# Setup of a fused adaLN block: order of two matrix loads, a matrix loaded in two halves, smaller modulation blocks and another dealing of attention steps

### What is the reference?

```python
mod = (silu(c) @ wmod).reshape(8, 6, 1, -1)
sa, ca, ga, sb, cb, gb = (mod[:, i] for i in range(6))   # ga, gb: sign kept, magnitude at least 0.25
h = layernorm(x) * (1 + ca) + sa
q, k, v = split(h @ W_qkv + b_qkv)
scores = (q @ k.T / scale) * band_mask(span=256)          # no softmax
x = x + ga * layernorm(scores @ v)
h = layernorm(x) * (1 + cb) + sb
# four experts, top-2 routing per token, all four computed
e0 = silu(h @ w1) * (h @ w3) @ w2
e1 = gelu(((h @ me_eq_w + be) @ me_wv + bv) @ me_wo @ c1w + ...) @ me_c2w
syn = h @ ce_syn_w + bs
e2 = two layernorms and an MLP on  syn + (syn @ ce_wv + ..) @ ce_wo + ..   , then gen_w
e3 = gelu(h @ ml_w1) @ ml_w2
x = x + gb * top2_mix(e0, e1, e2, e3)
```

### What does the change do?

The load of mwv moves from before the first block of m2 to between its two blocks. mwo is no longer named ahead: it is first named where it is used, so its load stands in the queue behind all of eqT and the modulation weights of columns 24 to 40. synL comes as two halves of 512 columns, each with its own semaphore. modulation(24, 40) becomes two calls of 8 columns, one between the blocks of e1t and one behind them; modulation(16, 24) moves behind both blocks of m2. The attention of both tiles is one chain of 96 steps: block 0 of m2 follows the modulation at once and takes steps 9 to 14 inside it, and m1 takes 38 steps, two behind each of six of its groups.

```diff
@@ -74,6 +74,7 @@
 SLOTS = {"wmod": 24, "qT": 4, "cwo": 4, "eqT": 4, "c1": 8, "wv": 4, "w1": 16, "w3": 16,
          "w2": 16, "c2": 8, "f1": 8, "f2": 8, "gen": 4, "ml1": 16, "ml2": 16}
 FUSED = {"m0": 4, "m1": 8, "m2": 4}
+PARTS = {"kT": 4, "synL": 2}
 WHOLE = ("kT", "cwv", "synL", "mwv", "mwo")
@@ -90,7 +91,8 @@
     for nm, n in SLOTS.items():
         dt_in(nm, [n, 128, SLOT])
     for nm in WHOLE:
-        dt_in(nm, [4, 128, SLOT] if nm == "kT" else [128, 8192])
+        n = PARTS.get(nm, 1)
+        dt_in(nm, [n, 128, 8192 // n] if n > 1 else [128, 8192])
     router_in = dt_in("router", [128, 32])
     rb_in = dt_in("rb", [1, 4])
     lb_in = dt_in("lb", [1, 4])
@@ -161,8 +163,8 @@
         names = ["mm", "act", "dve", "const", "ystore", "x1load", "h2load0", "h2load1", "x1st", "h2st", "routw"]
         names += [f"xload{i}" for i in range(4)]
-        names += [nm + "st" for nm in FUSED] + [nm + "ld" for nm in WHOLE]
-        names += [f"kTld{i}" for i in range(4)]
+        names += [nm + "st" for nm in FUSED] + [nm + "ld" for nm in WHOLE if nm not in PARTS]
+        names += [f"kTld{i}" for i in range(4)] + ["synLld0", "synLld1"]
         names += [f"wslot{i}" for i in range(NSLOT)]
         S = {n: es.enter_context(nc.semaphore(n)) for n in names}
         C = Counts()
@@ -200,6 +202,9 @@
             return slice(n * 512, (n + 1) * 512)
+        TWICE = {("m1", i) for i in (18, 19, 28, 29, 30, 31)}
+
+
         loads, ringpos = [], {}
         bank_of = {}
@@ -270,11 +275,11 @@
                 if C.counting and (0, nm, 0) not in loads:
                     loads.append((0, nm, 0))
-            def key_weight(i):
+            def part_weight(nm, i):
                 if C.counting:
-                    loads.append((0, "kT", i))
-                t.wait_ge(S[f"kTld{i}"], 16)
+                    loads.append((0, nm, i))
+                t.wait_ge(S[f"{nm}ld{i}"], 16)
             def whole_weight(nm):
                 ahead(nm)
@@ -407,12 +412,12 @@
                 ringed = isinstance(rhs_of, str)
                 for j in blocks:
                     if by_parts:
-                        key_weight(0)
+                        part_weight("kT", 0)
                     if ringed:
                         rhs = [weights((0, rhs_of, 2 * j + kh), 512) for kh in range(2)]
                     for m in range(8):
                         if by_parts and m % 2 == 0 and m:
-                            key_weight(m // 2)
+                            part_weight("kT", m // 2)
                         key = (nm, j, m)
                         p = take("F", key, "act")
                         for k in range(8):
@@ -427,6 +432,8 @@
                         mt.then_inc(S["mm"], C.sig("mm", key))
                         if count < steps:
                             next(work)
+                            if (nm, 8 * j + m) in TWICE:
+                                next(work)
                             count += 1
                     if ringed and rhs_of in COLUMN_OF:
                         nm_of, src = COLUMN_OF[rhs_of]
@@ -477,39 +484,40 @@
                 for s in range(steps):
                     next(work)
-            a = attention(0)
+            a = itertools.chain(attention(0), attention(1))
             product("m0", kT, "qT", range(1), a, 0, None, True)
             product("m0", kT, "qT", range(1, 2), a, 8)
             whole_weight("cwv")
-            whole_weight("synL")
-            product("f1t", cwv, synL, range(2), a, 0)
+            part_weight("synL", 0)
+            product("f1t", cwv, synL, range(1), a, 0)
+            part_weight("synL", 1)
+            product("f1t", cwv, synL, range(1, 2), a, 1)
             t.wait_ge(S["act"], C.at("act", "silc"))
             modulation(0, 16)
-            run(a, 5)
             column("wkb", of_whole(kT), "bq", 8)
+            column("t1c", of_whole(cwv), "bs", 8)
             key_constant()
             bias_rows()
-            column("t1c", of_whole(cwv), "bs", 8)
+            t.wait_ge(S["act"], C.at("act", ("f1t", 1, 7)))
+            product("m2", f1t, "cwo", range(1), a, 6, synL)
+            ahead("mwv")
+            product("m2", f1t, "cwo", range(1, 2), a, 8, synL)
+            modulation(16, 24)
             run(a, 4)
-            ahead("mwv")
-            t.wait_ge(S["act"], C.at("act", ("f1t", 1, 7)))
-            product("m2", f1t, "cwo", range(1), a, 8, synL)
-            modulation(16, 24)
-            product("m2", f1t, "cwo", range(1, 2), a, 8, synL)
-            ahead("mwo")
             whole_weight("mwv")
             product("e1t", mwv, "eqT", range(1), a, 8)
-            modulation(24, 40)
-            product("e1t", mwv, "eqT", range(1, 2), a, 7)
+            modulation(24, 32)
+            product("e1t", mwv, "eqT", range(1, 2), a, 8)
+            modulation(32, 40)
             column("t1m", of_whole(mwv), "be", 8)
-            a = attention(1)
             whole_weight("mwo")
             t.wait_ge(S["act"], C.at("act", ("e1t", 1, 7)))
-            product("e2t", mwo, e1t, range(2), a, 13)
+            product("e2t", mwo, e1t, range(1), a, 5)
+            product("e2t", mwo, e1t, range(1, 2), a, 8)
             column("t2m", of_whole(mwo), "t1m", 8)
-            run(a, 4)
             t.wait_ge(S["act"], C.at("act", ("e2t", 1, 7)))
-            product("m1", e2t, "c1", range(4), a, 31)
+            product("m1", e2t, "c1", range(4), a, 32)
+            run(a, 2)
             modulation(40, 48)
@@ -698,6 +706,8 @@
                     if st == 7:
                         rstd_of((hh, "ln1"), 0)
                     if 9 <= st <= 12:
+                        if st == 9 and hh == 0:
+                            s.wait_ge(S["dve"], C.at("dve", "ca"))
                         if st == 9 and hh:
                             s.wait_ge(S["h2st"], 16 * (hh if hh == 1 else hh - 1))
                         for fc in (2 * st - 18, 2 * st - 17):
@@ -746,6 +756,8 @@
                             S["act"], sig((hh, "ln2", "msq")))
                     if st == 41:
                         rstd_of((hh, "ln2"), 0)
+                    if st == 43 and hh == 0:
+                        s.wait_ge(S["dve"], C.at("dve", "cb"))
                     if st == 43 and hh == 1:
                         s.wait_ge(S["mm"], C.at("mm", "t1m"))
                     if 43 <= st <= 46:
@@ -792,25 +806,25 @@
                 s.dma_start(out=dst, in_=src).then_inc(S["const"], C.sig("const", "all", 16))
             s.wait_ge(S["const"], C.at("const", "all"))
             s.activation(silc[:], cfm[:], AF.Silu).then_inc(S["act"], sig("silc"))
-            a = attention(0)
+            a = itertools.chain(attention(0), attention(1))
             product("m0", range(1), a, 0)
             product("m0", range(1, 2), a, 8)
             store_images("m0", 4, hbufs[:, :])
-            product("f1t", range(2), a, 0, f1t)
-            run(a, 9)
-            product("m2", range(1), a, 8)
+            product("f1t", range(1), a, 0, f1t)
+            product("f1t", range(1, 2), a, 1, f1t)
+            product("m2", range(1), a, 6)
+            product("m2", range(1, 2), a, 8)
+            store_images("m2", 4, acc16[:, 0:8192])
             s.wait_ge(S["dve"], C.at("dve", ("mod", 23)))
             s.activation(gsign[:, 1, :], modc[:, 16:24], AF.Abs).then_inc(
                 S["act"], sig(("gate", 0)))
-            product("m2", range(1, 2), a, 8)
-            store_images("m2", 4, acc16[:, 0:8192])
-            product("e1t", range(1), a, 8, e1t)
-            product("e1t", range(1, 2), a, 7, e1t)
-            a = attention(1)
-            product("e2t", range(2), a, 13, e2t)
             run(a, 4)
+            product("e1t", range(2), a, 16, e1t)
+            product("e2t", range(1), a, 5, e2t)
+            product("e2t", range(1, 2), a, 8, e2t)
             s.wait_ge(S["m2st"], 16)
-            product("m1", range(4), a, 31)
+            product("m1", range(4), a, 32)
+            run(a, 2)
             store_images("m1", 8, acc16[:, 0:16384])
             s.wait_ge(S["dve"], C.at("dve", ("mod", 47)))
             s.activation(gsign[:, 3, :], modc[:, 40:48], AF.Abs).then_inc(
@@ -1065,14 +1079,16 @@
             high_low("bqk", bqk)
             high_low("bs", vecs[:, V_SYNB, :])
             high_low("be", vecs[:, V_EQB, :])
+            run(a, 1)
             modulation(0, 16)
             v.tensor_scalar_add(dcols[:, DC_CAPL:DC_CAPL + 8], modc[:, 8:16], 1.0).then_inc(
                 S["dve"], sig("ca"))
-            done("ca")
-            run(a, 5)
             column("wkb", bcol[:, 7, :], None, 8)
             done("wkb")
             v.tensor_copy(wkb[:], bcol[:, 7, :]).then_inc(S["dve"], sig("wkb16"))
+            column("t1c", t1c, vecs[:, V_CEBV, :], 8)
+            done("t1c")
+            high_low("t1c", t1c)
             v.wait_ge(S["mm"], C.at("mm", "c0"))
             v.tensor_copy(c0c, P[bank_of["c0"]][:, 0:1]).then_inc(S["dve"], sig("c0"))
```

(37 more changed lines are left out.)

### Where does the old version spend its time?

The page is one execution under the profiler, slowest core; times in us unless marked ns, Lnnn a source line. Parts: engine busy times, 40 slices in busy tenths (PEclk is TensorE's granted clock), DMA queues, the critical chain, the costliest instruction groups (busy, mean ns, idle before and its releaser), DMA issues.

```text
span 4135.3 us, 54435 instructions; the slowest of 8 cores (4101.9 to 4135.3 us)
## 1 busy us (share of the span) xinstructions
PE 4018.1 (97%) x20052; PEld 1852.3 (45%) x20052; DVE 1361.4 (33%) x2601; ACT 1121.9 (27%) x1724; POOL 317.6 (8%) x601
## 2 busy tenths in 40 slices
PE   7959999999999999999999999999999999999999
PEld 3425444444444444444444444444444444444444
DVE  0323335253141425253142335253133223231342
ACT  2224423232222223233231123333231120032301
POOL 1010000000000000000000000000000000000000
PEclk8779999999999999999999999999999999999999
DMA  9593755434454645434445645433444744334443
GB/s 167 103 197 68 194 92 122 82 103 77 76 95 82 170 77 128 82 103 76 77 73 96 178 81 124 82 107 72 77 72 77 166 84 72 82 73 76 71 82 77
DMA packets 123708, 412.88 MB, mean 100 GB/s; under 512 B 11577, under 2 KB 23229, under 8 KB 121022
## 3 DMA queue, kind: packets, MB, share of 16 engines
q0 software_dynamic: 89552, 318.81, 42.7%
q1 hardware_dynamic: 31072, 81.79, 5.5%
q10 hardware_dynamic: 2830, 8.81, 0.7%
HBM read 636.92 MB, written 49.28 MB: 166 GB/s over the span
## 4 chain that ended last, share of the span: by engine, by line
PE 95%; DMA 4%; issue 0%; POOL 0%; DVE 0%; ACT 0%; another core or an unknown queue 0%; DVEq 0%; POOLq 0%; ACTq 0%
PE p L286 53%; PE p L584 27%; PE p L653 5%; PE p L420 5%; DMA wring<-wv 2%; PE p L296 1%; DMA wring<-eqT 1%; PE p L295 1%; PE p L370 1%; DMA acc<-kT 1%; PE p L450 0%; POOL wring L1353 0%; PE p L547 0%; PE p L528 0%; PE p L345 0%
## 5 line engine op out<-in xcount | busy, mean ns | idle before, releaser
L286 PE MATMUL p<-hbuf,wring 128*128 128x512 bf16 x7680 | 1687.7, 380 | 16.8 <-DMA wring<-w 13.7
L286 PEld LDWEIGHTS p<-hbuf,wring 128*128 128x128 bf16 x7680 | 749.2, 98 | 920.2 <-issue 30.3
L584 PE MATMUL p<-u,wring 128*128 128x512 bf16 x5120 | 1115.2, 379 | 0.0
L584 PEld LDWEIGHTS p<-u,wring 128*128 128x128 bf16 x5120 | 501.0, 98 | 604.1
L841 ACT ACTIVATE u<-p,vecs_s 128x512 bf16<-128x512 f32 x384 | 263.5, 690 | 924.6 <-PE p L286 924.6
L1270 DVE TENSOR_TENSOR u<-stmp,p 128x512 bf16<-128x512 bf16 x256 | 176.1, 688 | 768.8 <-PE p L286 661.8
L865 ACT ACTIVATE stmp<-p 128x512 bf16<-128x512 f32 x256 | 153.2, 598 | 715.6 <-PE p L286 642.3
L286 PE MATMUL p<-xz,wring 128*128 128x512 bf16 x1536 | 332.8, 379 | 0.0
L1153 DVE TENSOR_TENSOR gtmp<-p,grow 128x512 f32<-128x512 f32 x192 | 132.8, 692 | 534.3 <-PE p L584 529.8
L1156 DVE SCALAR_TENSOR_TENSOR gtmp<-p,vecs_s,grow 128x512 f32<-128x512 f32 x192 | 144.1, 751 | 468.3 <-PE p L584 354.6
L1135 DVE SCALAR_TENSOR_TENSOR acc<-gtmp,dcols,acc 128x512 f32<-128x512 f32 x384 | 283.3, 743 | 0.0
(11 more groups left out here) (158 smaller groups left out, 2236.9 us busy)
## 6 DMA issues: line engine op xcount, KB each, us to landing
wring<-w POOLq DMA_DIRECT2D x192, 512.0 KB, 7.2
wring<-ml POOLq DMA_DIRECT2D x128, 512.0 KB, 5.2
wring<-m_sc POOLq DMA_DIRECT2D x80, 512.0 KB, 3.7
wring<-f POOLq DMA_DIRECT2D x64, 512.0 KB, 5.2
wring<-c POOLq DMA_DIRECT2D x40, 512.0 KB, 5.2
xz<-x_fm SPq DMA_DIRECT2D x32, 512.0 KB, 6.9
wring<-wv POOLq DMA_DIRECT2D x32, 512.0 KB, 10.1
x_sc<-xz SPq DMA_DIRECT2D x8, 2048.0 KB, 7.6
```

The source lines that it names most:

```text
L286: m = t.matmul(p[:, cols], lhs(k), rhs(k), start=k == 0, stop=k == n - 1)
L584: m = t.matmul(p[:], w[:, k, :], u[:, k, half(n)], start=k == 0, stop=k == 15)
```

### What were the times without the change?

| | |
|---|---|
| time, median of 3 runs | 4121.93 us (4121.57 to 4128.87) |
| profiled execution's own time | 4137.11 us |
| span of its slowest core (5); all cores | 4135.3 us; 4101.9 to 4135.3 us |
| PE busy over the span | 4018.1 us (97%) |
| PE busy in 0 to 450 us | 364.44 us |
| load of mwo (2048 KB) in 200 to 300 us, issue to landing | 21.7 us |
| stores of m2 and of x1 (2048 KB each) in 200 to 300 us, issue to landing | 38.9 and 21.3 us |
| last product group of m2 ends; e1t block 0 starts | 208.3 us; 245.4 us |
| e1t block 1 (8 groups, no attention step with matmuls between) | 282.57 to 297.85 us |

### What happened to the run time?

Slower: a run takes 0.71% more time than it did.

The change makes the kernel slower: the ratio of its times to those of the kernel before is 1.0071 (95% interval 1.0042 to 1.0101), with 4151.54 and 4155.52 us for the changed kernel against 4121.57 to 4128.87 us. The forecast was 4098 us. (In some executions the cores of one die ran slower at a lower clock; they are left out of every ratio, and where the only profile of a kernel is such a one, the four cores of the other die alone are read.)

The account below looks back on a forecast made before the run. TensorE was taken to set the time nearly everywhere, standing still for loads in the setup. The terms 49.6 + 3 + 6 - 13 - 7 - 6 - 3 - 3 gave about 27 us, taken as 24: 4098 us, range 4080 to 4113.

Parts of the forecast that it names:

- The wait for eqT goes: Setup, ahead of e1t: mwo behind eqT and the modulation weights removes 49.6 us of waiting; about 13 us stays.
- The smaller terms ahead of e2t: Setup up to e2t: new waits of 7 us for mwo and about 6 for wv, about 3 from cwo loaded later.
- Loading synL in halves: Setup: loading synL as two halves was claimed to save about 3 us.
- The denser end of the attention in m1 may cost 3 us: End of m1, ahead of the experts: the attention ending more densely was claimed to cost perhaps 3 us.
- Nothing later absorbs it: Behind the setup: the gain of about 27 us, taken as 24, stays whole, as TensorE is the limit there.
- The clock: Setup: at 0.64 in the stall, it may stay low at new short waits, so 24 us and not 27.
- The other side: Setup and attention end: late slots for cwo, wv, wmod, mwo and stalls cost 50 us, about 4132 us; slower 0.03.

### Why was the prediction wrong?

The forecast was 4098 us, 24 us less than before. Measured was a ratio of 1.0071 (1.0042 to 1.0101), some 29 us more. The main cause is the new dealing of the second tile's attention: no step of it in the first half of e2t, and all of steps 8 to 45 inside m1. Put alone into the kernel before, with its loads in their old order, it measured 1.007 (1.0042 to 1.0098), as much as the whole change. It costs in two ways: the eight slots of the weight ring leave none for the next part of c1, and the attention ends too densely just ahead of the experts.

- **The wait for eqT goes: right.** It was forecast that 49.6 us of waits for eqT and the modulation weights go when mwo no longer stands ahead of eqT, and that 13 us stay, because two modulation weights ahead of eqT need the slots of cwo. In the mean of the cores the kernel before waited 40.0 us for eqT and 7.0 us for the modulation weights there; in the changed one 13.0 us for those weights and 0.9 us for eqT stayed. With the naming ahead of mwo taken out of the kernel before, and nothing else, the ratio was 0.996 (0.994 to 0.9979): that line alone gives 16 us.

- **The smaller terms ahead of e2t: two costs right in kind but too small, one in the wrong place.** Forecast were 7 us of waiting for mwo, 6 for wv and 3 for the first loads of m2; measured were 11.3 and 8.2, and of the last nothing, but 7.2 us for wmod in the first modulation plus 4.3 us in which TensorE waited for nothing the profile shows. TensorE reached that modulation at 92 us and not at 101 (means), ahead of the last slots. Two short waits were not forecast (2.4 us for VectorE emptying the modulation columns, 0.7 us for the squares). Loading synL in halves gave 5.4 us and not 3. These turn the 30 us that the forecast had up to the start of e2t (its 27 without the 3 for the end of m1) into about 8 us of shorter waits; with 6 us from a higher clock, e2t started 14.5 us earlier.

- **"The denser end of the attention in m1 may cost 3 us": this step failed.** The stretches from the start of e2t to the end of the experts' first layer took 34.8 us more. With the six double steps moved to the middle of m1 the two shrank by 12.2 us (ratio 1.0028, 1.0001 to 1.0055): at the dense end VectorE was still normalising when the modulation columns wanted it, and x of the third tile landed late for the statistics. So the end alone costs four times the forecast.

- **The slots in m1 were missing from the sum.** The forecast followed the ring of eight slots through m2 and e1t and stopped there. In m1, two parts of c1 are held to the end of block 0, and steps 13 to 15 of the attention bring four parts of m0 and two of wv: eight. This term stood at nothing in the sum, without a reason. GpSimd stood 85.24 us, with the DMA engines 0.10 busy in 300 to 350 us, and TensorE then waited 10.7 us for c1. With four weights (the next two parts of c1 and two of wv) loaded to a place outside the ring, the stretch from e2t to the experts took 14.5 us less and the ratio was 1.003 (1.0018 to 1.0041). With these places and the earlier double steps together, the changed kernel stands at 1.0004 (0.9993 to 1.0015).

- **"Nothing later absorbs it": wrong also for the good part.** When e2t begins earlier, the second tile wants its x earlier, and x waits for the store of the first tile's result and for its last steps. With m1 dealt as before in the changed kernel, 8.9 us of that wait appeared; with only mwo named late in the kernel before, 9.1 us. The new dealing avoids this wait by keeping five steps of the first tile for e2t, and pays for it in m1: 1.0071 with it, 1.0009 without it.

- **The clock: right in kind behind e2t, wrong ahead of it.** The forecast took off 3 us, as the clock might stay low where new short waits stand. Up to e2t it went the other way: the same matmuls ran in 6 us less outside the waits (granted clock in 50 to 100 and 200 to 250 us 0.95 and 0.84, before 0.88 and 0.66, means over the cores). Behind it, 6 of the 26.5 us lost between e2t and the experts are not waits. The granted clock was 0.80 in 350 to 400 us (0.50 in 357 to 365), behind the wait for c1, and a group of eight matmuls took 3.57 us there and 1.89 us elsewhere, the 1.2 and the 2.4 GHz level. With both repairs the clock in 350 to 400 us was 1.00. The Trainium skill, TensorE: Matmul & The Clock Gate, section "Wait — 56ns, not 53.3ns?", gives 426.7 ns from start to start for 512 columns cold and 215.7 ns warm; over eight matmuls that differs by 1.69 us, and the trace agrees with 1.68.

- **The other side was named, at the wrong spot.** The strongest counter-case was that eight slots make each load wait for a late release, at 4132 us. Both of its parts, late slots and a dense end, happened, but the slots were pictured for cwo, wv, wmod and mwo and not for c1, and 10 us slower was named where 29 were measured.

Some of it stays open. With both repairs the first expert layer ends 4.5 us earlier than before by the mean of the cores, yet the time of the slowest core is not shorter (1.0004). That may come from the profile of the kernel before, a long execution (mean span of its cores 4118.3 us): over all executions of the same comparison the mean span of the cores is 4112.8 us with both repairs and 4114.2 before. Of the 34.8 us, 7.9 remain with both repairs, of which the waits for the scores (sT), the modulation columns and the normalised tile (hA) explain about 5. The waits for mwo, wv and wmod ahead of e2t were not tried one by one; with only the naming of mwo taken out, e2t started at 254.5 us (mean) and not at 270.7, so the other moves ahead of e2t cost about 16 us there, and which one is not shown.

### What carries over to other kernels?

When a load is moved or work is dealt anew, write down for every block which slots of the ring it holds and until when: a block that holds its own weights to its end, with guests that fill the rest, leaves nothing to prefetch the next block with, and its sign in a profile is an idle DMA share ahead of a wait. A stall removed early in a chain brings forward every consumer behind it, so ask of each one (here x of the next tile) whether its data can come earlier too. And of a change with several parts, time each part alone: here one removed line gives 0.4%, and a companion part takes 0.7%.

### What did the runs show of the hardware that was not expected?

- In the profile of the changed kernel the even cores reached the experts at 442.6 to 445.9 us and the odd ones at 426.7 to 431.1 us, with the same program; in another of its executions cores 1, 3, 4 and 6 were the late ones by their spans (4144.3 to 4153.9 us against 4123.3 to 4134.0). The spans show a pairing: in the 76 executions behind these ratios whose spans are on record, cores 0 and 1, 2 and 3, 4 and 5, 6 and 7 always ended 5.7 to 29.5 us apart (median 18.6), and either of the two could be the late one; of cores 1 and 2, 3 and 4, 5 and 6, 7 and 0, 101 of 304 ended within 5 us. So one core of each pair sets the time. The Trainium skill, HBM Reference, section "Specifications (TRN2)", says that two cores of a domain share its bandwidth; that would fit one core of a pair falling behind, but no run here shows that the shared bandwidth is the cause.
- When all cores load the setup's fp32 weights, a core's DMA engines are full (share 1.05 in 50 to 100 us) at 184 GB/s counted in what they write as bf16; over the whole kernel HBM reads are 636.92 MB against 412.88 MB moved, so the reads run at up to twice the figure, at most 368 GB/s by this estimate. The Trainium skill, HBM Reference, section "Specifications (TRN2)", puts a core's share at about 358 GB/s with both cores of a pair streaming, which is near that bound; the read rate itself was not measured.
- In the kernel before, the 2 MB store of m2 on ScalarE's queue took 38.9 us to land while GpSimd's queue was catching up; the stores of x of the same size, on SyncE's queue, had a median of 7.6 us over the whole kernel. The Trainium skill, DMA: Bandwidth & Descriptors, section "Issuing engines are not separate DMA queues", says that DMAs of all issuing engines interleave on the same 16 engines, and these rows agree: loads set free late can delay a store beside them as well.
